# A recommendation tower on eight cores: three warm passes at the end, and a last sum over five blocks

**Profile.** One profiled execution on the slowest core, in us unless ns is written; L12 is line 12 of the kernel. 1 busy time (PEld: TensorE's weight loads), 2 busy tenths in 40 slices (PEclk: granted clock), 3 DMA queues, 4 the chain that ended last, 5 costly groups with the idle time before them and its releaser, 6 DMA issues.

```text
span 324.2 us, 5081 instructions; the slowest of 8 cores (321.9 to 324.2 us)
## 1 busy us (share of the span) xinstructions
PE 310.3 (96%) x1346; PEld 233.4 (72%) x1346; DVE 266.1 (82%) x652; ACT 256.0 (79%) x926; POOL 225.3 (70%) x221
## 2 busy tenths in 40 slices
PE   8978999999999999999999999999999999999977
PEld 3656878766777867677777677767777777887855
DVE  2649979798799899789768978899878997778881
ACT  1349798895987987998889988998799888858841
POOL 6746989889888889897978798776345554423530
PEclk9999999999999999999999999999999999999997
DMA  6714121405004804200430042005100000000000
GB/s 176 238 44 92 43 60 21 122 4 130 12 4 103 260 8 98 85 2 5 96 90 5 4 97 86 6 3 137 42 2 1 1 2 0 0 2 1 1 0 2
DMA packets 13040, 16.90 MB, mean 52 GB/s; under 512 B 3479, under 2 KB 8889, under 8 KB 12883
## 3 DMA queue, kind: packets, MB, share of 16 engines
q1 hardware_dynamic: 10163, 15.89, 17.1%
q0 software_dynamic: 2848, 0.68, 2.6%
HBM read 15.31 MB, written 1.24 MB: 51 GB/s over the span
## 4 chain that ended last, share of the span: by engine, by line
PE 60%; ACT 16%; DVE 16%; issue 6%; another core or an unknown queue 1%; POOL 0%; DVEq 0%; POOLq 0%
PE ps L871 15%; PE ps L875 13%; PE ps L872 13%; PE ps L773 9%; ACT ps L561 8%; DVE lanes L686 6%; ACT lanes L561 6%; DVE lanes L681 4%; PE ps L836 4%; DVE pair L593 2%; PE ps L818 2%; ACT x1h L493 1%; PE ps L849 1%; DVE w2l L640 1%; PE ps L757 1%
## 5 line engine op out<-in xcount | busy, mean ns | idle before, releaser
L871 PE MATMUL ps<-w2h,x1h 128*128 128x512 f32 (+1 forms) x320 | 143.5, 449 | 5.3 <-DVE lanes L681 3.5
L561 ACT ACTIVATE ps<-ps,x 128x128 f32<-128x128 f32 x484 | 134.2, 397 | 15.4 <-PE ps L875 15.3
L875 PE MATMUL ps<-w2h,x1l 128*128 128x512 f32 (+1 forms) x320 | 124.3, 389 | 1.1 <-DVE x1l L624 1.1
L686 DVE SCALAR_TENSOR_TENSOR lanes<-ps,x,lanes 128x128 f32<-128x128 f32 x412 | 114.9, 339 | 10.8 <-PE ps L875 5.9
L872 PE MATMUL ps<-w2l,x1h 128*128 128x512 f32 (+1 forms) x320 | 123.7, 386 | 0.0
L561 ACT ACTIVATE lanes<-ps,x 128x128 f32<-128x128 f32 x352 | 103.0, 428 | 18.1 <-PE ps L875 17.3
L415 POOL DMA_INDIRECT emb<-table,rows x89 | 99.0, 1113 | 25.6 <-issue 12.4
L681 DVE TENSOR_TENSOR lanes<-ps,lanes 128x512 f32<-128x512 f32 x121 | 81.8, 680 | 19.8 <-ACT ps L561 14.6
L445 POOL TENSOR_TENSOR lanes<-lanes 128x512 f32<-128x512 f32 (+2 forms) x93 | 82.0, 882 | 8.8 <-DVE lanes L681 2.5
L871 PEld LDWEIGHTS ps<-w2h,x1h 128*128 128x128 f32 x320 | 60.2, 188 | 30.6 <-issue 10.2
L435 POOL TENSOR_TENSOR lanes<-lanes 128x512 f32<-128x512 f32 x32 | 43.2, 1352 | 49.9 <-DVE lanes L681 34.1
(11 more groups left out here) (54 smaller groups left out, 124.4 us busy)
## 6 DMA issues: line engine op xcount, KB each, us to landing
fac<-fields SPq DMA_DIRECT2D x25, 234.0 KB
fac<-fields SPq DMA_DIRECT2D x10, 175.5 KB
w2x<-w SPq DMA_DIRECT2D x3, 512.0 KB
emb<-table,rows POOLq DMA_INDIRECT x89
mlps<-mlp SPq DMA_DIRECT2D x1, 1410.0 KB, 9.2
fac<-fields SPq DMA_DIRECT2D x10, 117.0 KB
fields<-emb SPq DMA_DIRECT2D x15, 53.6 KB
w2x<-w SPq DMA_DIRECT2D x1, 580.5 KB
```

Of the source, the lines that this page charges most:

```text
L561: scale = act.activation(to[:, at], bank[:, at], ACT.Copy, scale=x0[:, t, m:m + 1])
L686: fma = dve.scalar_tensor_tensor(out=to[:, at], in0=bank_at(t, n)[:, at], scalar=x0[:, t, m:m + 1], in1=to[:, at], op0=ALU.mult, op1=ALU.add)
L871: pe.matmul(dst, hi, w2h[:, w], start=True, stop=False)
L875: pe.matmul(dst, lo, w2h[:, w], start=False, stop=True).then_inc(bank_full, 1)
```

**Starting point.**

| | before |
|---|---|
| median of three runs | 327.0 us (326.46 to 328.22) |
| the profiled execution: own time | 326.01 us |
| its span on the slowest core (core 7) | 324.2 us |
| spans of cores 0 to 7 | 322.0, 322.8, 321.9, 323.2, 323.3, 322.4, 322.1, 324.2 us |
| mean granted TensorE clock of cores 0 to 7 | 0.995, 0.995, 0.995, 0.989, 0.989, 0.995, 0.995, 0.995 |
| TensorE busy on core 7 | 310.3 us (96%) |
| VectorE, ScalarE, GpSimd busy on core 7 | 266.1, 256.0, 225.3 us |
| first layer's last products (L806 x8) on cores 0, 3, 4 and 7 | 2.08, 2.08, 2.08, 1.31 us |
| second layer (L818 x16) on cores 0, 3, 4 and 7 | 2.48, 3.65, 3.65, 3.51 us |

**Computes.**

```python
def cin_layer(x0, xk, W, b):
    out = jnp.einsum('bhd,bmd,shm->bsd', xk, x0, W) + b[None, :, None]
    return jax.nn.relu(out)

x1 = cin_layer(x0, x0, W1, b1)           # x0: (2048, 39, 16), x1: (2048, 128, 16)
x2 = cin_layer(x0, x1, W2, b2)           # x2: (2048, 128, 16)
z = jnp.concatenate([x1.sum(axis=-1), x2.sum(axis=-1)], axis=-1)
h = jnp.concatenate([z, dense_ctx], axis=1)
h = jnp.maximum(h @ W_top1 + b_top1, 0.0)   # 272 -> 512
h = jnp.maximum(h @ W_top2 + b_top2, 0.0)   # 512 -> 256
y = h @ W_top3                              # 256 -> 1
```

**Patch.** The last tile's kind has four steps of GpSimd and VectorE together instead of two. In the two new ones GpSimd folds lane two from four blocks to two and from two to one, right after its merge. VectorE's last sum then reads lane one and the first block of lane two: five blocks. TensorE does three warm passes ahead of the last `sum_x2` instead of one.

```diff
-            ((1, 1, 0), (4, 3, 1), ..., (9, 7, 0), (9, 9, 0)), 2)
+            ((1, 1, 0), (4, 3, 1), ..., (9, 7, 0), (9, 9, 0)), 4)
...
-WARM_AT_END = 1
+WARM_AT_END = 3
...
+            def fold_two(t, step):
+
+                two = lanes[:, t % SETS, 1, :]
+                n = LANE >> step
+                pool.wait_ge(tree, STEPS0[t] + step)
+                pool.tensor_tensor(two[:, 0:n], two[:, 0:n], two[:, n:2 * n], ALU.add).then_inc(tree, 1)
...
                         if step == 0:
                             merge(t - 1)
-                        elif step < KIND[t - 1].steps and KIND[t - 1] is not LAST:
+                        elif KIND[t - 1] is not LAST:
                             add_up(t - 1, step)
+                        elif step < KIND[t - 1].steps - 1:
+                            fold_two(t - 1, step)
...
             def sum_last(t):
 
-                both = lanes[:, t % SETS, 0:LANES - 1, :].rearrange("p l (b s) -> p s (l b)", s=S)
+                rest = lanes[:, t % SETS, :, :].rearrange("p l n -> p (l n)")[:, 0:LANE + S]
                 dve.wait_ge(added, ADDED0[t + 1])
-                dve.wait_ge(tree, STEPS0[t] + 1)
+                dve.wait_ge(tree, STEPS0[t] + KIND[t].steps - 1)
                 wait(dve, x2_set, t - SETS + 1)
-                dve.tensor_reduce(x2s[:, t % SETS, :], both, AX.X, ALU.add).then_inc(tree, 1)
+                dve.tensor_reduce(x2s[:, t % SETS, :], rest.rearrange("p (b s) -> p s b", s=S), AX.X, ALU.add).then_inc(tree, 1)
```

More of the change, by code:

```diff
@@ L126 @@
 LAST = Kind({0: 0, 2: 1, SHORT: 2}, (3, 4, 7),
-            ((1, 1, 0), (4, 3, 1), (5, 5, 0), (6, 4, 1), (8, 8, 0), (9, 7, 0), (9, 9, 0)), 2)
+            ((1, 1, 0), (4, 3, 1), (5, 5, 0), (6, 4, 1), (8, 8, 0), (9, 7, 0), (9, 9, 0)), 4)
 KIND = [LAST if t == NT - 1 else LIGHT if CHUNK_OF[t] == NQ - 1 else LOADED for t in range(NT)]
```

**Outcome.** The kernel now needs 0.58% less time.

| | before | after |
|---|---|---|
| median | 327.0 us (20 executions) | 324.58 us (20 executions, 323.41 to 327.93) |
| ratio | | 0.9942, 95% interval 0.9919 to 0.9964: 1.2 to 2.6 us less, 1.9 in the middle |
| the profiled execution: own time, span of its slowest core | 326.01 us, 324.2 us (core 7) | 324.3 us, 322.4 us (core 1) |
| cores under a mean granted clock of 1.000 in the profiled execution | 8 of 8 | 0 of 8 |

A forecast was written before the change was run, and what follows sets the result against it. From the last sum on, every step was taken to wait for the one before. Gains of 0.7 + 1.65 - 0.1 = 2.25 us on core 7, up to 3.2 on cores 3 and 4; 2.7 off 327.0 gave 324.3, range 323.3 to 325.7.

The forecast's parts named there:

- The shorter sum: VectorE's last sum on core 7: five blocks instead of eight, 1.88 to 1.18 us, 0.7 us saved.
- GpSimd's folds are in time: GpSimd's two new folds before the last sum: about 1.35 us, ending near 313.0, ahead of the sum's start at 313.79.
- The passes hide behind the sum: TensorE's three warm passes before the last `sum_x2`: end at 315.4, just when it can start, costing at most 0.1 us.
- The layers at full clock: Second layer's sixteen matmuls with the clock up: 1.75 us, 1.65 less; first layer's last products on cores 3, 4: about 1 more.
- the sum for a core like 7: Total gain on core 7: 0.7 + 1.65 - 0.1 = 2.25 us; up to 3.2 on cores 3 and 4.
- a way to end slower: Some core's clock falls anyway and passes overrun the sum's wait by 1.5 us or more: about 328.9 us; slower, chance 0.04.

**Why the prediction came true, and where its sum was off.**

The forecast was 324.3 us, 2.7 less than before; 324.58 was measured, inside the range of 323.3 to 325.7. The mechanism held, but that the number came so near is partly luck: the ratio's middle is 1.9 us less, and a second timing gave 2.8 us less in the medians.

**Main cause.** The kernel became faster by 2.4 us in the medians (327.0 to 324.58) mainly because TensorE kept its full clock through the last two layers. Before, it idled 2.12 us while VectorE summed and ScalarE did its ReLU, as the product's line on core 7 shows:

```profile
316.05 0.39 PE L783 MATMUL ps<-w2x,x2r 128*128 128x8 f32 x2 [2.12 <-ACT x2r L500]
```

The granted clock was then 0.50 (1.2 GHz) for part of the tail on every core; with three passes in that gap it stayed at 1.00 (2.4 GHz). With the passes alone, the tail from the warm pass to the last output shrank from 9.95 us in the mean of eight cores to 8.42 on each; with the shorter sum as well it is 7.76. So 1.53 us are the clock's and 0.66 the sum's. Taken in the other order, with the shorter sum first and one pass, the tail is 9.17 us in the mean: 0.78 and then 1.41 for the passes. On the one core that kept its clock with one pass it was 7.75, that of the change, so the passes give nothing but the clock. The Trainium skill says of this clock, in "TensorE: Matmul & The Clock Gate", Part 1, that it has these two levels and that "the default state is throttled, and activity releases the throttle". The trace agrees: the second layer lay at 0.50 on core 7 before (318 to 320 us) and at 1.00 on core 1 after. On core 0 before, the clock rose from 0.51 (316 to 318 us) to 1.00 (318 to 320 us) while TensorE was busy.

**The shorter sum.** Forecast: five eighths of 1.88 us, 0.7 saved. It takes 1.25 us, so 0.63 were saved. The proportion left out a fixed part: from 1.87 us for 1,024 numbers and 1.25 for 640, a number costs 1.6 ns and the start about 0.2 us.

**GpSimd's folds are in time.** Forecast 1.35 us, done near 0.8 us before the sum. They took 1.26 us and ended 0.85 us before it. Right.

**The passes hide behind the sum.** Forecast: three passes fill the gap, take 2.6 us and cost at most 0.1. They took 2.81 us with their last drain. The product started 0.06 us later against ScalarE's end than it had, and its chain to the copy was shorter by as much, so that the copy of its result began 3.02 us after the passes' start where it had begun 3.64 after: the whole 0.62 of the sum arrived.

**The layers at full clock.** Forecast: the second layer 1.75 us, 1.65 less on the slowest core. It took 2.11 on the chain. So it gave 1.29 us. This term was mis-sized: sixteen records at 0.11 us leave out that the last one lasts 0.27 us by itself at full clock (its drain). By an estimate from the records, that is 0.16 of the missing 0.36 us. The rest lies in the layer's first record, which lasts 0.38 us, and in a short wait in its middle. On core 7 the sum of the forecast also had nothing for the first layer, which went from 1.31 to 1.16 us. Both layers together went from 4.71 to 3.29 us on core 7, 1.42 less. On core 4, which ran both at 0.50, the chain before was:

```profile
315.18 2.08 PE ps L806 x8
317.25 3.46 PE ps L818 x16
```

Its 5.54 us became the same 3.29, a gain of 2.25. So the sum for a core like 7, forecast 2.25 us, was 2.03 to 2.05 by the tails, and for cores 3 and 4, forecast 3.2, it was 3.1.

**From the cores to the time.** I took 2.7 us off, between the two kinds of core, and 2.4 came off the medians; the ratio's interval ends at 2.6, so 2.7 was slightly too much by it. When the changed kernel was timed a second time it ran at 324.18 against 327.02, where 2.7 lies well inside the interval. Part of the difference is a loss that the sum of the forecast did not have, though it was named as a way to end slower: with the three passes, 13 of 160 cores were still under a mean clock of 1.000, at least one in 9 of 20 executions, and each time such a core was the slowest. Those executions had a median of 326.4 us, the other eleven 324.1. In the second timing it was 2 of 80 cores. Another part may be which core is slowest, as that is also settled ahead of the tail: a late core that gains only 2.0 us weighs more than one on time that gains 3.1. No run separates this. Core 1 of the profiled execution after began its last warm passes 2 us behind core 7; it was 0.4 us behind at 30 us and 1.8 at 34, where its chain of waits holds a transfer that core 7's chain does not:

```profile
28.07 3.90 DMA fac<-fields
```

The tail's gain adds to such a core as to any other, but its lateness stays. A clock that is low on some core in spite of the passes was thus real and rare, and even such executions had a median under the 327.0 of before. That it falls behind the passes, or that the passes themselves ran at the low clock, no trace shows.

**How much fill the clock wanted.** The idle time is that ahead of the last `sum_x2` in the profiled execution; the count is of cores with a mean clock under 1.000 over the counted executions of a kernel; they ran on more than one chip.

| kernel | idle, us | cores under 1.000 |
|---|---|---|
| before: one pass, long sum | 2.12 | 336 of 336 |
| one pass, short sum | 1.48 | 74 of 88 |
| two passes, short sum | 0.63 | 5 of 64 |
| three passes, long sum | 0.43 | 3 of 56 |
| three passes, short sum (the change) | under 0.1 | 15 of 240 |
| the same, and the copy's wait filled | under 0.1 | 2 of 120 |

With two more executions of the last kernel, of 330.29 and 331.49 us, in which three of 16 cores were under 1.000, its count is 5 of 136.

Two passes did as well as three. What takes the clock from the last few cores stays open: filling the next gap, of 0.37 us, made no difference beside the changed kernel (2 of 88 against 2 of 80), and no trace has such a core.

**What to carry to other kernels.**

Where a short chain of dependent steps ends a kernel and TensorE has the last long stage, look at the granted clock behind each idle gap on every core, not only on the slowest: gaps of 1.5 to 2.1 us cost 1.4 to 1.5 us in the mean here. Work that nobody reads, put in the gap and sized to end before the awaited operand comes, got that back for nothing; leaving 0.6 us idle was as good as filling all of it. Price the last matmul of a group with its drain (0.27 us, not 0.11), and a reduction with its fixed part.

**What the runs showed of the hardware.**

In this tail an idle gap of 1.48 us was enough for the clock to fall on most cores, and with one of 2.12 us it fell on all; more fill left fewer. The fall can show later than the gap: core 7 before the change had a granted clock of 0.94 from 316.8 to 317.8 us, while it ran the first layer's last records, and 0.50 from 317.8, though its long gap had ended at 316.05. On core 3 it fell inside the gap, which ended at 313.99: 1.00 from 313.0 to 313.4 us and 0.50 from 313.6 to 313.9. Cores of one execution differ: with one pass and the short sum, core 4 had a tail of 7.75 us and core 5 one of 10.19.

VectorE's reduction cost more for each number in the sum whose numbers lie apart. Groups of the kernel after by form (busy us, mean ns of one):

```profile
L638 DVE TENSOR_REDUCE z1t<-x1f 128x32 f32<-128x512 f32 x5 | 3.4, 672 | 0.0
...
L705 DVE TENSOR_REDUCE x2s<-lanes 128x128 f32<-128x640 f32 x1 | 1.3, 1254 | 0.0
L638 DVE TENSOR_REDUCE z1t<-x1f 128x16 f32<-128x256 f32 x3 | 1.2, 409 | 0.0
...
L638 DVE TENSOR_REDUCE z1t<-x1f 128x24 f32<-128x384 f32 x2 | 1.1, 540 | 0.0
```

The sums of x1 (L638), over neighbouring numbers, take 409, 540 and 672 ns for 256, 384 and 512 numbers, 1.03 ns a number; the last sum (L705), over numbers 128 apart, takes 1,254 ns for 640 and 1,871 before for 1,024, 1.6 ns a number. The two kinds differ also in how many numbers make one result (16 against 5 and 8), so no run shows the spacing alone.
